# Node degrees of a hypergraph layer: from TensorE products to accumulating VectorE products

### What does this kernel compute?

```python
def hypergraph_conv(x, adj, W, b):
    H = (adj != 0).astype(x.dtype)
    w = adj.reshape(N, -1)[:, :C]            # adj's first row
    xw = jnp.einsum('ncd,hd->nch', x, W)
    Dn = jnp.einsum('nce,ne->nc', H, w)      # weighted node degree
    Dn = jnp.where(Dn > 0, 1.0 / Dn, 0.0)
    Be = H.sum(axis=1)
    Be = jnp.where(Be > 0, 1.0 / Be, 0.0)
    m = Be[:, :, None] * jnp.einsum('nce,nch->neh', H, xw)
    return Dn[:, :, None] * jnp.einsum('nce,neh->nch', H, m) + b

h = layer_norm(relu(hypergraph_conv(x, adj, W1, b1)), gamma, beta)
y = hypergraph_conv(h, adj, W2, b2)          # y + x, layer norm
```

### Which lines change?

Each of eight VectorE instructions multiplies one node tile of `slab` (1,024 wide) with adj's first row, broadcast to all partitions by a new DMA into `ytmp`, and sums along the row into a column of `dn`. The TensorE products, their banks and `w_cols` go. Two weight chunks (W_L2A) are split on VectorE ahead of the x2 norms in place of behind T; the two W_BETA chunks are cast on ScalarE behind three U casts and split on VectorE later; `u_split(4)` moves ahead of `x2_apply(1)`, the copy of `betaW` behind the next square root, and one `invert` ahead of a low half.

```diff
 (TensorE)
+                    if t == 0:
+                        pe.wait_ge(w_split, W_ORDER.index(W_BETA[1]) + 1)
...
-                    if e == 0:
-                        open_bank(("dn", h, 0))
-                    for i in range(4):
-                        mm = nc.tensor.matmul(psum(("dn", h, 0))[:, 2 * i:2 * i + 2], ht_slot(c)[:, P * i:P * (i + 1)], w_cols[:, 2 * e:2 * e + 2],
-                                              start=(e == 0 and i == 0), stop=(e == NT - 1), skip_group_check=True)
...
+                        elif f == FC - 1:
+                            mm.then_inc(ht_used.sem, ht_used.one(c))
 (DMA)
+            sp.wait_ge(norm_ready.sem, norm_ready.at(("x2", (NT - 2, NT - 1))))
+            apart(sp)
+            sp.dma_start(ytmp[:], wrow).then_inc(wrow_in, 16)
 (ScalarE)
-            for i in W_ORDER[W_ORDER.index(W_BETA[0]):]:
+            for i in (W_L2A, W_L2A + 1):
                 split_weight(i)
...
-            for i in range(4):
+            for i in range(3):
                 utile(i)
+            for i in W_ORDER[W_ORDER.index(W_BETA[0]):]:
+                split_weight(i)
+            utile(3)
             root(("x2", (0, 1)))
             utile(4)
             for g in PAIRS:
                 x2(g)
+                if g + 1 in PAIRS:
+                    root(("x2", (2 * g + 2, 2 * g + 3)))
                 if g == 0:
...
-                if g + 1 in PAIRS:
-                    root(("x2", (2 * g + 2, 2 * g + 3)))
 (VectorE)
             u_split(2)
+            for i in (W_L2A, W_L2A + 1):
+                split_weight(i)
             x2_sum(0)
...
             moments(("x2", (2, 3)), False)
+            u_split(4)
             x2_apply(1)
-            u_split(4)
...
+            def node_weight(n):
+                if n == 0:
+                    dve.wait_ge(wrow_in, 16)
+                else:
+                    dve.wait_ge(dn_made, n)
+                if n == 4:
+                    dve.wait_ge(bank_done.sem, bank_done.at(("Z", 0, 1)))
+                junk = stage[:, N:2 * N] if n < 4 else W_hi[:, W_L0 * HALF:W_L0 * HALF + N]
+                nc.vector.scalar_tensor_tensor(out=junk, in0=slab[:, N * n:N * (n + 1)].bitcast(F32), scalar=1.0, in1=ytmp[:],
+                                               op0=ALU.mult, op1=ALU.mult, accum_out=dn[:, n:n + 1]).then_inc(dn_made, 1)
+
+            node_weight(0)          # behind the first ten make_ht, ahead of T's be
...
                 make_ht(c)
-                if c - HT_AHEAD < 4:
-                    split_weight((*W_BETA, W_L2A, W_L2A + 1)[c - HT_AHEAD])
+                if c - HT_AHEAD < 3:
+                    node_weight(c - HT_AHEAD + 1)
...
-                dve.wait_ge(bank_done.sem, bank_done.at(label))
-                nc.vector.tensor_reduce(dn[:, c], psum(label)[:, 0:8].rearrange("p (t k) -> p t k", k=2), AX.X, ALU.add).then_inc(...)
+                dve.wait_ge(dn_made, 4 * h + 4)
...
             weights_of_nodes(0)
+            node_weight(4)
+            node_weight(5)
+            split_weight(W_BETA[0])
...
             invert(("h", (0,)))
+            split_weight(W_BETA[1])
+            node_weight(6)
             rows_sum(1)
             rows_gather(1)
             moments(("h", (1,)))
+            invert(("h", (1,)))
             lo_job(("Z", 1, 0), fmajor(P_hi, 1, 0), fmajor(P_lo, 1, 0))
-            invert(("h", (1,)))
             lo_job(("Z", 1, 1), fmajor(P_hi, 1, 1), fmajor(P_lo, 1, 1))
+            node_weight(7)
             weights_of_nodes(1)
             for s in range(EARLY_H, STEPS):
                 rows_step(s)
```

More of the change, by code:

```diff
@@ L44 @@
 W_BETA = [W_L2B, W_L2B + 1]
-W_ORDER = [W_L0, W_L0 + 1, W_L1, *W_BETA, W_L2A, W_L2A + 1, W_L3, W_L3 + 1, W_L3 + 2]
+W_ORDER = [W_L0, W_L0 + 1, W_L1, W_L2A, W_L2A + 1, *W_BETA, W_L3, W_L3 + 1, W_L3 + 2]
 T_LAG, Y_LAG = 3, 4
@@ L107, in job_labels @@
     job(*(("T", e) for e in range(NT)))
-    taken += [(k, h, f) for h in range(2) for k, f in (("Z", 0), ("Z", 1), ("dn", 0))]
-    ended += [("Z", 0, 0), ("Z", 0, 1), ("dn", 0, 0)]
+    taken += [("Z", h, f) for h in range(2) for f in range(FC)]
+    ended += [("Z", 0, 0), ("Z", 0, 1)]
     for s in range(STEPS):
         if s == EARLY_H:
-            ended += [("Z", 1, 0), ("Z", 1, 1), ("dn", 1, 0)]
+            ended += [("Z", 1, 0), ("Z", 1, 1)]
         if s < NT:
@@ L169, in read_labels @@
     out += [("L1", t) for t in range(NT)]
-    out.append(("dn", 0, 0))
     for s in range(STEPS):
-        if s == EARLY_H:
-            out.append(("dn", 1, 0))
         if s < NT:
@@ L189, with build @@
 LAST_NORMS = [("x4", (t,)) for t in LAST]
-def build(nc, x, xT, adj, adjT, diag, weights, rows, cols, eye, out):
+def build(nc, x, xT, adj, adjT, diag, weights, rows, cols, eye, wrow, out):
     ctx = ExitStack()
@@ L232, in build @@
         betaW = sb("betaW", F)
-        cols_sb = sb("cols_sb", 12 + NT)
-        w_cols = sb("w_cols", 2 * NT, F32R)
+        cols_sb = sb("cols_sb", 12)
         stats = sb("stats", 4 * 6)
@@ L291, in build @@
         const_in, rows_in, const_made, beta_made = (sem(n) for n in ("const_in", "rows_in", "const_made", "beta_made"))
-        x_in, diag_in, diag_added, diag_back, w_made, stored = (sem(n) for n in ("x_in", "diag_in", "diag_added", "diag_back", "w_made", "stored"))
+        x_in, diag_in, diag_added, diag_back, stored = (sem(n) for n in ("x_in", "diag_in", "diag_added", "diag_back", "stored"))
+        wrow_in, dn_made = sem("wrow_in"), sem("dn_made")
         xt_first_in, first_hi, first_split = (sem(n) for n in ("xt_first_in", "first_hi", "first_split"))
@@ L311, in reader @@
                 return beta_read, label
-            if kind in ("L0", "dn", "h", "y"):
+            if kind in ("L0", "h", "y"):
                 return psum_read, label
@@ L430, in _ @@
                 sp.dma_start(slab_raw[:, N * n:N * (n + 1)], adj[P * n:P * (n + 1), :]).then_inc(adj_full[n], 16)
-            for i in W_ORDER[W_ORDER.index(W_L2A):]:
+            for i in (W_L2A, W_L2A + 1, W_L3, W_L3 + 1, W_L3 + 2):
                 load_weight(i)
@@ L665, in rows_step @@
                                 j == 0, j == HC - 1, (bank_done, label) if t % 2 and j == HC - 1 else None)
-            pe.wait_ge(w_made, 2)
             for h in range(2):
@@ L827, in _ @@
             split_weight(W_L1)
-            act.wait_ge(const_in, 32)
-            nc.scalar.copy(w_cols[:].rearrange("p (e k) -> p e k", k=2)[:, :, 0], cols_sb[:, 12:12 + NT]).then_inc(w_made, 1)
             root_degrees(0)
@@ L990, in make_htl @@
                 if c == 0:
-                    dve.wait_ge(bank_done.sem, bank_done.at(("dn", 1, 0)))
+                    dve.wait_ge(bank_done.sem, bank_done.at(("Z", 1, 1)))
                 elif c == HTL_STAGES[0]:
@@ L1123, in _ @@
             split_weight(W_L1)
-            dve.wait_ge(w_made, 1)
-            w_pairs = w_cols[:].rearrange("p (e k) -> p e k", k=2)
-            nc.vector.tensor_tensor(w_pairs[:, :, 1], cols_sb[:, 12:12 + NT], w_pairs[:, :, 0].bitcast(F32), ALU.subtract).then_inc(w_made, 1)
             for k, norm in enumerate(NORMS[:3]):
@@ L1232, in weights_of_nodes @@
             def weights_of_nodes(h):
-                label = ("dn", h, 0)
                 c = slice(4 * h, 4 * h + 4)
-                dve.wait_ge(bank_done.sem, bank_done.at(label))
-                nc.vector.tensor_reduce(dn[:, c], psum(label)[:, 0:8].rearrange("p (t k) -> p t k", k=2), AX.X, ALU.add).then_inc(psum_read.sem, psum_read.one(label))
-                dve.wait_ge(psum_read.sem, psum_read.at(label))
+                dve.wait_ge(dn_made, 4 * h + 4)
                 link(nc.vector.tensor_scalar(dinv[:, c], dn[:, c], LEAST, None, ALU.max))
@@ L1476, in of_core @@
             "diag": np.concatenate([adj[b, P * t:P * (t + 1), P * t:P * (t + 1)].T for t in range(NT)], axis=1),
-            "cols": np.concatenate([cols, adj[b, 0].reshape(NT, P).T], axis=1),
+            "cols": cols,
+            "wrow": np.broadcast_to(adj[b, 0], (P, N)),
         }
@@ L1482 @@
     nc = bacc.Bacc("TRN2", target_bir_lowering=False, num_devices=B)
-    names = ("x", "xT", "adj", "adjT", "diag", "weights", "rows", "cols", "eye")
+    names = ("x", "xT", "adj", "adjT", "diag", "weights", "rows", "cols", "eye", "wrow")
     aps = [nc.dram_tensor(k + "_dram", in_maps[0][k + "_dram"].shape, F32, kind="ExternalInput").ap() for k in names]
```

### What did one profiled run look like?

One profiled execution on the slowest core, in us unless ns is written; L12 is line 12 of the kernel. 1 busy time (PEld: TensorE's weight loads), 2 busy tenths in 40 slices (PEclk: granted clock), 3 DMA queues, 4 the chain that ended last, 5 costly groups with the idle time before them and its releaser, 6 DMA issues.

```text
span 256.2 us, 4140 instructions; the slowest of 8 cores (255.2 to 256.2 us)
## 1 busy us (share of the span) xinstructions
PE 248.3 (97%) x1626; PEld 226.8 (89%) x1626; DVE 152.4 (59%) x406; ACT 81.9 (32%) x173; POOL 28.4 (11%) x38
## 2 busy tenths in 40 slices
PE   8899999999989999999999999999999999999993
PEld 7589999888989988888999999978889888899992
DVE  2548988888698794249873397987045311153344
ACT  4659313372314311135542050212047212330000
POOL 0000000000000000011442110327600000000220
PEclk9999999999999999999999999999999999999999
DMA  6999999600030000000000000000000000000112
GB/s 143 299 309 331 287 317 343 219 1 3 23 59 4 0 3 0 0 0 3 0 3 1 3 0 0 3 0 0 3 0 0 0 3 0 1 0 4 41 45 82
DMA packets 9412, 16.21 MB, mean 63 GB/s; under 512 B 944, under 2 KB 4400, under 8 KB 9392
## 3 DMA queue, kind: packets, MB, share of 16 engines
q1 hardware_dynamic: 9392, 15.94, 20.2%
HBM read 14.89 MB, written 1.05 MB: 62 GB/s over the span
## 4 chain that ended last, share of the span: by engine, by line
PE 76%; DVE 15%; ACT 3%; DMA 2%; issue 2%; SPq 0%; DVEq 0%; ACTq 0%
PE banks L456 57%; PE banks L678 6%; DVE A_lo L959 3%; PE banks L600 2%; PE banks L601 2%; PE banks L684 2%; DMA W_raw<-weights_dram 2%; DVE stats L1003 2%; PE banks L539 2%; PE banks L545 2%; DVE P_lo L949 1%; DVE xres L1035 1%; PE banks L542 1%; PE banks L654 1%; ACT W_hi L788 1%
## 5 line engine op out<-in xcount | busy, mean ns | idle before, releaser
L456 PE MATMUL banks<-A_hi,slab 128*128 128x512 f32 x128 | 39.9, 391 | 0.0
L456 PEld LDWEIGHTS banks<-A_hi,slab 128*128 128x128 f32 x128 | 24.0, 188 | 5.4 <-DVE slab L949 0.3
L456 PE MATMUL banks<-A_lo,slab 128*128 128x512 f32 x64 | 24.9, 389 | 0.0
L777 ACT ACTIVATE std<-mv,eps 128x2 f32<-128x2 f32 (+2 forms) x24 | 7.1, 296 | 52.4 <-DVE mv L1013 52.4
L456 PE MATMUL banks<-slab,A_hi 128*128 128x256 f32 x128 | 23.1, 283 | 0.0
L1410 POOL TENSOR_SCALAR stage<-stage,negm,rstd 128x512 f32<-128x512 f32 x8 | 6.2, 772 | 125.7 <-DVE rstd L1028 125.7
L1410 POOL TENSOR_SCALAR xres<-ytmp,negm,rstd 128x256 f32<-128x256 f32 x14 | 10.7, 772 | 85.0 <-DVE rstd L1028 85.0
L456 PEld LDWEIGHTS banks<-slab,A_hi 128*128 128x128 f32 x128 | 20.0, 192 | 0.0
L949 DVE TENSOR_TENSOR slab<-ytmp,slab 128x512 fp32r<-128x512 f32 x8 | 5.5, 693 | 23.2 <-ACT slab L931 23.2
L514 PE MATMUL banks<-P_lo,A_hi 128*128 128x256 f32 x64 | 18.2, 285 | 0.0
L513 PE MATMUL banks<-P_hi,A_hi 128*128 128x258 f32 x64 | 18.2, 284 | 0.0
(11 more groups left out here) (162 smaller groups left out, 664.0 us busy)
## 6 DMA issues: line engine op xcount, KB each, us to landing
A_raw<-adjT_dram SPq DMA_DIRECT2D x16, 256.0 KB, 8.3
slab_raw<-adj_dram SPq DMA_DIRECT2D x8, 512.0 KB, 16.3
W_raw<-weights_dram SPq DMA_DIRECT2D x10, 256.0 KB, 14.2
xres<-x_dram SPq DMA_DIRECT2D x1, 1024.0 KB, 14.5
xT_raw<-xT_dram SPq DMA_DIRECT2D x3, 256.0 KB, 5.4
out_dram<-xres SPq DMA_DIRECT2D x3, 256.0 KB, 2.7
rows_sb<-rows_dram SPq DMA_DIRECT2D x1, 640.0 KB, 12.7
ytmp<-diag_dram SPq DMA_DIRECT2D x1, 512.0 KB, 10.6
```

The lines of the kernel that those rows point to most:

```text
L456: mm = nc.tensor.matmul(o, s, v, start=(start and i == 0), stop=(stop and i == len(passes) - 1), skip_group_check=True)
L777: nc.scalar.activation(std[:, i:i + len(norm[1])], v, ACT.Sqrt, bias=eps[:]).then_inc(std_ready.sem, std_ready.one(norm))
```

### How long did it take before?

| what | value |
|---|---|
| time, median of 3 runs | 259.82 us |
| the profiled execution: its own time, its span | 257.98 us, 256.2 us |
| TensorE (PE) busy | 248.3 us, 97% of the span |
| VectorE (DVE) busy | 152.4 us, 59% |
| ScalarE (ACT) busy | 81.9 us, 32% |
| granted TensorE clock, 8 cores | 0.994 to 0.999 |
| node-degree products, L684, 128x2 from a 128x128 weight load | 64 |
| make_ht of one 128x512 tile, L984 | 0.42 us |
| split of one weight chunk, L1066 | 0.68 us |

### What happened to the run time?

Faster: a run takes 1.1% less time than it did.

The changed kernel takes 256.95 us (median of 4 runs, 256.26 to 257.63) against 259.64 us before: a ratio of 0.9887, 95% interval 0.9871 to 0.9903, so 1.1% faster. In a later set of runs on one chip it took 255.92 us against 259.45 us, 0.985 (0.9813 to 0.9887). The forecast was 256.3 us.

What follows compares the result with a forecast made beforehand. TensorE was taken to bound the kernel from 89 to 118 us: 6.6 us plus stalls of 0.6 and 0.4 us gave 7.6 us at most, reduced by VectorE's delays to about 3.5 us net; 256.3 us, between 254.0 and 258.7 us.

Steps and rivals of the forecast that it cites:

- TensorE's term: In the 16-tile chain, removing node-degree products cuts four wide products from 1.37 us a tile to 0.96 us, saving 6.6 us.
- The price of an accumulating product: On VectorE, one 1,024-wide product summed along its row was estimated at 1.2 us, so eight take 9.6 us.
- The rival way: Ahead of y, accumulating products take nearer 2 us, eight cost 6 us more, kernel about 262 us; no separate chance given.
- VectorE's queue holds TensorE up ahead of y by 2 to 4 us, y at about 115.5 us: Before y, degrees 4 to 7 and two late splits precede the row sums, idling TensorE 2 to 4 us.
- The reordering gives 1.0 us, by ending waits of 0.6 and 0.4 us: The earlier last U half split should end a 0.6 us TensorE stall, the earlier casts one of 0.4 us.
- From there TensorE is busy to the end again, so the gain is carried whole: From y's start to the kernel's end, TensorE never idles, so about 3.5 us net is kept.

### Why was the prediction right in size and wrong in one step?

The main cause: taking 64 narrow products off TensorE, which had no idle time there, removes up to about 7 us, and VectorE, which got the work, hands about half of it back where it stands ahead of something TensorE needs next. With the new VectorE products cut from 1,024 to 16 columns (the degrees then cover 16 edges only) the kernel took 252.36 us against 259.7 us before; with the four of node tiles 0 to 3 at full width again it still took 252.56 us. The full change took 256.95 us and, in a second set, 255.92 us. So the four for node tiles 4 to 7, 1.22 us each, cost some 3.4 to 4.4 us, and the other four nothing that can be told from noise. Of this cost 2.66 us is time that TensorE loses ahead of y, the products with the second weights (from the first wide product to y it takes 26.20 us with them and 23.54 us without); the rest lies behind y, where some cores fall to half clock.

- **TensorE's term** (6.6 us, by 0.96 us for four wide products in place of 1.37 us a tile): right in kind, 0.4 us too small. Thirty of them took 6.98 us, 0.93 us for four, so 16 x 0.44 = 7.0 us. The whole stretch from the first wide product to y fell from 29.84 us to 23.55 us with narrow VectorE products, 6.3 us, with a wait of 0.84 us left in it.
- **The price of an accumulating product** (estimate 1.2 us): right. It took 1.22 us, the next instruction began 1.15 us later, and the read of the sum took 0.08 us beside it. The rival way, 2 us each and 262 us in all, did not come.
- **VectorE's queue holds TensorE up ahead of y by 2 to 4 us, y at about 115.5 us**: right. On the slowest core the waits were 0.84 and 2.41 us and y began at 114.98 us, 26.20 us behind the first wide product where it was 29.84 us before.
- **The reordering gives 1.0 us, by ending waits of 0.6 and 0.4 us**: right in kind. Alone on the kernel before it gave 1.7 us (interval of the ratio 0.9895 to 0.9951, so 1.3 to 2.7 us). The wait of 0.6 us is gone on all cores; the other is gone on most, with 0.3 us left on some. In the traces the way from the last product ahead of the first of these waits to the first wide product is shorter by the same 1.7 us (29.55 and 27.87 us, medians of eight cores), so the two waits had cost more than the 1.0 us that their lengths on the slowest core add up to.
- **"From there TensorE is busy to the end again, so the gain is carried whole"**: this step failed, twice. First, the granted clock fell to 0.50, the lower of its two levels, around the end of the wait of 2.41 us (from 0.3 us before it to 1.4 us behind it), on four of eight cores in one profile and five in another, and such a core took 4.3 to 4.6 us for products that took 3.05 us at full clock. With eight filler products in that wait no core showed it, nor did one where the VectorE products were narrow and the wait was 0.84 us; on one chip the time with fillers was 255.13 us in place of 255.92 us. The Trainium skill, TensorE: Matmul & The Clock Gate, under What's actually happening, says that the array's default state is the half clock and that activity releases it. The trace agrees in so far as, from 12 us to the kernel's last microseconds, the fall came only around the longest wait; but three or four cores of eight kept 1.00 through the same wait. Second, the node degrees had two places in the rotation of eight PSUM banks. Without them every later job moves by two, and the list of jobs is padded to a multiple of eight at one point, ahead of the fourth layer's A3 jobs. So these come to banks of other jobs than before: the second A3 job takes the bank of the last X2 job, not that of the second, and waits for its split, which it does not need yet. It is a wait of 0.8 us near 220 us on all eight cores, 100 us behind the change; the last 84 us of TensorE's work take 85.01 us in place of 83.97 us. With two empty places put in the list the wait was gone on all cores and the stretch took 83.97 us again.

The sum, counted from layer 2's first L1 products (60.44 us on the profiled core before, 60.57 us on core 2 after): 1.3 us is gained up to the first wide product and 3.64 us from there to y, and 1.22 us is lost behind y, so 3.7 us on core 2, which kept full clock. Core 0, with the stretch at half clock, loses 2.89 us behind y and keeps 2.0 us. The forecast counted 3.7 us up to y and nothing behind it, and put the net at 3.5 us; in fact it was 4.9 us up to y, and 1.2 to 2.9 us went behind it. So the total was near (2.7 us gained in the first set, 3.5 us in the second) in part by luck: two errors had opposite signs.

What stays open: how much of the time the half-clock stretch costs, how much of the first 256.95 us is a low clock early in the kernel (0.84 to 0.94 between 16 and 34 us in that profile, 1.00 in the second set's), and why only some cores fall to half clock after the same wait. In the traces the half-clock stretch is 1.5 us for a core that has it; in the time of the slowest core a single pair on one chip gave 0.8 us, with overlapping intervals. In that pair's profiles the kernel with fillers had another half-clock stretch, near 8 to 12 us on four cores, which were its slowest, and the other kernel had none there.

### What carries over to other kernels?

Work moved from a saturated engine to one with 40% idle time is free only where nothing that the saturated engine needs next stands behind it: four products of 1.22 us in front of a free stretch cost nothing that could be told from noise, four in front of a row sum cost about 4 us. Go through the helper's queue up to the next thing it owes, and leave what is needed late for later. When a job is taken out of a rotating list of buffers, compare each later job's predecessor before and after, for the shift can make a wait 100 us away; and count a wait of a few microseconds on a saturated TensorE with what the clock may add behind it.

### What was not expected of the hardware?

- With one and the same wait of 2.41 us (2.40 to 2.42 us on the 16 cores of two profiles), four cores of eight, and five in the second profile, fell to a granted clock of 0.50 and the others stayed at 1.00. With the two empty places in the bank list three fell, at waits of 2.36 and 2.37 us. The fall came between 0.4 us before the end of the wait and 1.6 us behind it. On core 0 of the first profile it lasted from about 115.5 to 119 us, and the engine was busy without a gap in all of it.
- A like stretch at 0.50 lies near 8 to 12 us on 17 of the 56 cores of the experiments' seven profiles, and on none in the first profiles of the two kernels. In the second profile with fillers the four cores that had it began the wide products at 88.1 to 88.6 us, the others at 86.8 to 87.7 us.
- Between 16 and 34 us the clock was 0.84 on cores 0 to 3 and 0.93 or 0.94 on the others in the first profile of the changed kernel, and 0.94 or 0.95 on cores 0 to 3 in that of the kernel before; in all seven profiles of the experiments it was 1.00 on all eight cores, with TensorE as busy. These windows are of cores 0 and 4 of the changed kernel, 24 to 28 us:

```profile
24.00:28.00 4.00, 4.00 (x33) 0.81 1.05 340
24.00:28.00 4.00, 4.00 (x36) 1.00 1.06 351
```

The Trainium skill, TensorE: Matmul & The Clock Gate, under Seeing it yourself, tells of a limiter that holds a die at 13/16 of the clock, 0.81, once three of its cores run dense matmuls. The value agrees, and so does its being common to a die: 0.84 on each of cores 0 to 3. But all eight cores were just as busy in the seven later profiles and kept 1.00, so in this case it was the exception.
